# Wide attention and the ternary stage in another order, and the experts' second biases added as their results leave PSUM

## The diff under test

- Router: the matmuls that turn the gates and multiply them by b2, and the four additions to x, are gone. After its last two pieces of work TensorE gets 30 and 88 small matmuls on a constant.
- Experts: b2 comes as 256 more columns of each expert's second weights. ScalarE copies them to a buffer; the copy of the result out of PSUM leaves ScalarE and becomes an addition on VectorE, behind the third split of a tile and ahead of `flip_out`.
- Wide attention: GpSimd takes the root for the norm first; ScalarE and VectorE take the turned probabilities out ahead of the next batch's q; TensorE projects k and v after turning the probabilities.
- Ternary stage: two buffers for the normed rows, and statistics, norm, size and turning half a pair to a pair earlier.
- Also the place of one memset in an attention stage.

```diff
@@ attention, gpsimd
+            pool.memset(ones[:, :], 1.0).then_inc(set_up.sem, 1)
             if returns:
                 returns.ask(pool, 0)
             root(0)
             if returns:
                 returns.ask(pool, 1)
-            pool.memset(ones[:, :], 1.0).then_inc(set_up.sem, 1)
@@ router, vector
-            def add_bias(c):
-                dve.wait_ge(owed.sem, owed.at(c, 1))
-                for g in range(2):
-                    t = c * CK + 2 * g
-                    last = dve.tensor_tensor(kit.x[:, t:t + 2, :].rearrange("p t c -> p (t c)"), ps_bias(c, g),
-                                             kit.x[:, t:t + 2, :].rearrange("p t c -> p (t c)"), ALU.add)
-                last.then_inc(added.sem, 1)
-            for c in range(NCH):
-                add_bias(c)
@@ router, tensor
             turn_scores(NCH - 1)
-            pe.wait_ge(const_in.sem, const_in.at(0, 1))
-            turn_gates(0)
-            turn_gates(1)
-            owe(0)
+            warm(pe, kit, idle, 30)
             rank(NCH - 1)
-            owe(1)
-            turn_gates(2)
-            owe(2)
-            turn_gates(3)
-            owe(3)
+            warm(pe, kit, idle, 88)
@@ experts, scalar
-            def send(n):
-                act.wait_ge(down.sem, down.at(n, pairs))
-                if n >= 2:
-                    act.wait_ge(y_sent[n % 2].sem, y_sent[n % 2].at(n // 2 - 1, 1))
-                act.activation(y_out[n % 2][:, :], ps_y[n % 2][:, :, :].rearrange("p h c -> p (h c)"), ACT.Identity
-                               ).then_inc(summed.sem, 1)
+            def bring_bias(n):
+
+                act.wait_ge(summed.sem, summed.at(n - 2, 1))
+                act.activation(bias_down[n % 2][:, :], w_raw[n % 2][1][:, FT * C:FT * C + C], ACT.Identity
+                               ).then_inc(planted.sem, 1)
@@
                 rectify(n, 2)
-                if n:
-                    send(n - 1)
                 if more:
                     high(n + 1, 2)
                 rectify(n, 3)
                 if more:
                     high(n + 1, 3)
-            send(n_tiles - 1)
+                    bring_bias(n + 1)
@@ experts, vector
+            def send(n):
+                dve.wait_ge(down.sem, down.at(n, pairs))
+                dve.wait_ge(planted.sem, planted.at(n, 1))
+                if n >= 2:
+                    dve.wait_ge(y_sent[n % 2].sem, y_sent[n % 2].at(n // 2 - 1, 1))
+                dve.tensor_tensor(y_out[n % 2][:, :].rearrange("p (h c) -> p h c", h=2), ps_y[n % 2][:, :, :],
+                                  bias_down[n % 2][:, :].unsqueeze(1).broadcast_to([P, 2, C]), ALU.add
+                                  ).then_inc(summed.sem, 1)
@@
                 split(n, 2)
+                if n:
+                    send(n - 1)
                 if more:
                     flip_out(n + 1)
                     low(n + 1, 2)
@@ wide attention, gpsimd
             for b in range(B):
+                if b + 3 < B:
+                    root(b + 3)
+                if b + 1 < B:
+                    low_v(b + 1)
                 if b + 2 < B:
                     low_kv(b + 2)
-                if b + 1 < B:
-                    low_v(b + 1)
-                if b + 3 < B:
-                    root(b + 3)
@@ wide attention, scalar
                 weigh(b)
+                turn_out(b)
                 if b + 1 < B:
                     high(b + 1, 0)
-                turn_out(b)
-                if b + 1 < B:
                     high(b + 1, 1)
                     high_v(b + 1)
@@ wide attention, tensor
                 if b + 1 < B:
-                    project(b + 1)
+                    project_q(b + 1)
                 turn(b)
+                if b + 1 < B:
+                    project_kv(b + 1)
                 weigh(b)
@@ ternary, gpsimd
+            root(2)
             for n in range(NT):
-                ahead = n // 2 + 2
-                if n % 2 == 0 and ahead < pairs:
-                    root(ahead)
+                even = n % 2 == 0
+                if even and n // 2 + 3 < pairs:
+                    root(n // 2 + 3)
                 make_whole(n)
-                if n % 2 and ahead < pairs:
-                    rows_whole(ahead)
+                if even and n // 2 + 2 < pairs:
+                    rows_whole(n // 2 + 2)
@@ ternary, scalar
-                if n % 2 and ahead < pairs:
-                    round_rows(ahead)
-                if n % 2 == 0 and n and n // 2 + 1 < pairs:
+                if even and n // 2 + 2 < pairs:
+                    round_rows(n // 2 + 2)
+                if even and n and n // 2 + 1 < pairs:
                     flip_out(n // 2 + 1)
@@ ternary, vector
+            statistics(2)
+            norm(2)
             for n in range(NT):
-                ahead = n // 2 + 2
+                even = n % 2 == 0
                 hide(n)
-                if n % 2 == 0 and ahead < pairs:
-                    statistics(ahead)
+                if even and n // 2 + 3 < pairs:
+                    statistics(n // 2 + 3)
                 measure(n)
                 if n == 0:
                     plant(2)
-                if n % 2 and ahead < pairs:
-                    size(ahead)
-                    units(ahead)
+                if even and n // 2 + 2 < pairs:
+                    size(n // 2 + 2)
+                    units(n // 2 + 2)
                 if n > 1:
                     store(n - 2)
-                if n % 2 == 0 and ahead < pairs:
-                    norm(ahead)
+                if not even and n // 2 + 3 < pairs:
+                    norm(n // 2 + 3)
@@ ternary, tensor
-                if n % 2 == 0 and n and n // 2 + 1 < pairs:
-                    flip(n // 2 + 1)
+                if n % 2 and n // 2 + 2 < pairs:
+                    flip(n // 2 + 2)
```

More of the change, by code:

```diff
@@ L1461, in __init__ @@
         self.places = space.take("places", [P, NT, TOP], U32)
-        self.w_raw = [[space.take(f"w_raw_{n}{s}", [P, w]) for n, w in (("up", CT * FF + FT), ("down", FT * C))]
+        self.w_raw = [[space.take(f"w_raw_{n}{s}", [P, w]) for n, w in (("up", CT * FF + FT), ("down", FT * C + C))]
                       for s in range(2)]
+        self.bias_down = [space.take(f"bias_down{s}", [P, C]) for s in range(2)]
         at = space.free[0][0]
@@ L1505, in router @@
         tmp = [work.take(f"tmp{k}", [P, CK, E, E]) for k in range(2)]
-        gates_t = [work.take(f"gates_t{s}", [E, CHUNK]) for s in range(2)]
-        b2 = work.take("b2", [E, C])
         ps_y = ctx.enter_context(nc.psum_tensor(f"{tag}_ps_y", [P, CHUNK], F32))
@@ L1537, in router @@
         const_in = kit.counter("const_in")
[L1538 to L1541, removed]
         rows_in.begin(1)
@@ L1544, in router @@
         const_in.begin(1)
-        for s_ in (*x_here, turned, taken, owed, added):
+        for s_ in x_here:
             s_.begin(1)
@@ L1569, in those @@
             return slice(c * CK, (c + 1) * CK)
-        def ps_bias(c, g):
-            return ps_t[:, g, :] if c % 2 == 0 else (ps_h[2], ps_y)[g][:, :]
         @block.sync
@@ L1578, in _ @@
             sp.dma_start(kit.ctx_t[:, :], dram["ctx_t"]).then_inc(ctx_in.sem, 16)
-            sp.dma_start(b2[:, :], dram["b2"].rearrange("o (e c) -> (o e) c", e=E)).then_inc(const_in.sem, 16)
+            sp.dma_start(routing.bias_down[0][:, :], dram["w_down"][0:P, FT * C:FT * C + C]).then_inc(const_in.sem, 16)
             for c in range(NCH):
@@ L1586, in _ @@
             sp.wait_ge(ctx_in.sem, ctx_in.at(0, 1))
+            sp.wait_ge(const_in.sem, const_in.at(0, 1))
             sp.wait_ge(scattered.sem, scattered.at(0, TOP * NT))
@@ L1626, in grow @@
                 act.activation(grown_scores[:, :, :], scores[:, :, :], ACT.Exp).then_inc(grown.sem, 1)
[L1628 to L1632, removed]
             flip_out(0)
@@ L1647, in _ @@
                         grow(c - 1)
-            take_gates(0)
-            take_gates(1)
             grow(NCH - 1)
-            take_gates(2)
-            take_gates(3)
         @block.vector
@@ L1784, in _ @@
             gate(NCH - 1)
-            dve.wait_ge(const_in.sem, const_in.at(0, 1))
-            for c in range(NCH):
-                add_bias(c)
         @block.tensor
@@ L1832, in rank @@
                           ).then_inc(ranked.sem, 1)
[L1834 to L1851, removed]
             idle = ps_y[:, 0:P]
@@ L1886, in router @@
         s_.end(1)
-    for s_ in (turned, taken, owed, added, varied, rooted, normed, flipped, shaped, cut, up, bent, hid_cut, down, scored, gated, grown, summed,
+    for s_ in (varied, rooted, normed, flipped, shaped, cut, up, bent, hid_cut, down, scored, gated, grown, summed,
                ranked, put):
@@ L1909, in experts @@
         x_raw = routing.x_raw
+        bias_down = routing.bias_down
         y_out = [work.take(f"y_out{s}", [P, 2 * C]) for s in range(2)]
@@ L1947, in experts @@
         biased = kit.counter("varied")
```

(45 more changed lines are left out.)

## The program it belongs to

```python
# experts (layer 0), T = 2048 rows, 8 experts, the best two of each row
score = relu(xf @ rw1 + rb1) @ rw2 + rb2
gate = softmax(where(top2(score), score, -inf))
for e in range(8):
    h = relu(xf @ W1[e] + b1[e])
    y = h @ W2[e] + b2[e]
    out = out + gate[:, e:e + 1] * y

# wide attention (layer 3): one head of 256
q = query @ Wq + bq;  k = key @ Wk + bk;  v = value @ Wv + bv
out = softmax(q @ k.T) @ v

# ternary feed-forward (layer 3), activations rounded to 8 bits, weights to -1, 0, 1
gate = silu(bitlinear(x, w_gate));  up = bitlinear(x, w_up)
out = bitlinear(gate * up, w_down)
```

## The kernel as it stood

| what | value |
|---|---|
| time, median of 3 runs | 2573.76 us (2572.46 to 2575.99) |
| the profiled execution | 2581.01 us, its span 2578.9 us |
| TensorE, VectorE, ScalarE, GpSimd busy | 87%, 68%, 42%, 25% of the span |
| experts, 1040 to 1280 us | TensorE busy 231.74 of 240 us, VectorE 187.69, granted clock 1.00 |
| router's end, 974 to 1010 us | granted clock 0.57; the rows of the first expert tiles are asked for at 994.76 |
| wide attention, 2376 to 2466 us | TensorE busy 58.71 of 90 us, VectorE 49.64, granted clock 0.81 |
| ternary stage, 2476 to 2579 us | TensorE busy 66.12 of 103 us, VectorE 69.21, ScalarE 59.08, GpSimd 72.81, granted clock 0.79 |

### One profiled run, no edit

One profiled execution on the slowest core, in us unless ns is written; L12 is line 12 of the kernel. 1 busy time (PEld: TensorE's weight loads), 2 busy tenths in 40 slices (PEclk: granted clock), 3 DMA queues, 4 the chain that ended last, 5 costly groups with the idle time before them and its releaser, 6 DMA issues. The chain is left out here.

```text
span 2578.9 us, 49450 instructions
## 1 busy us (share of the span) xinstructions
PE 2242.0 (87%) x18724; PEld 1732.8 (67%) x18732; DVE 1740.8 (68%) x3228; ACT 1094.2 (42%) x1713; POOL 642.3 (25%) x719
## 2 busy tenths in 40 slices
PE   6999989799989988999968887999888888997666
PEld 4666679556668757999954555888845446887633
DVE  5777657566646476787747775677567776885576
ACT  3444445344435443666624442434234432222365
POOL 2334311122211153242133321001112220001156
PEclk9999989899989997999989998999899998998877
DMA  3101100000010223666311100000000000001000
GB/s 134 74 37 73 74 20 13 11 9 8 8 40 10 70 82 111 221 216 219 140 45 34 33 24 4 4 7 9 16 17 16 15 8 5 3 3 52 1 9 25
DMA packets 41906, 122.28 MB, mean 47 GB/s; under 512 B 5960, under 2 KB 21215, under 8 KB 33440
## 3 DMA queue, kind: packets, MB, share of 16 engines
q1 hardware_dynamic: 33168, 76.46, 8.5%
q0 software_dynamic: 8592, 43.85, 5.0%
HBM read 91.17 MB, written 29.10 MB: 47 GB/s over the span
## 5 line engine op out<-in xcount | busy, mean ns | idle before, releaser
L680 DVE TENSOR_REDUCE a_top<-a_ps_unit 128x4 f32<-128x1024 f32 x128 | 156.9, 1226 | 177.4 <-PE a_ps_unit L831 176.8
L549 ACT ACTIVATE b_probs<-b_ps_unit 128x1024 f32<-128x1024 f32 x128 | 131.2, 1025 | 277.1 <-PE b_ps_unit L849 276.2
L549 ACT ACTIVATE a_probs<-a_ps_unit 128x1024 f32<-128x1024 f32 x128 | 131.4, 1027 | 248.8 <-PE a_ps_unit L853 248.8
L680 DVE TENSOR_REDUCE b_top<-b_ps_unit 128x4 f32<-128x1024 f32 x128 | 156.9, 1226 | 102.5 <-PE b_ps_unit L831 102.3
L445 POOL TENSOR_TENSOR b_o_lo<-b_o_one,b_o_hi 128x256 fp32r<-128x256 f32 x64 | 46.5, 727 | 386.5 <-ACT b_o_hi L555 386.5
L849 PE MATMUL b_ps_unit<-b_qk 32*128 32x256 f32 x1024 | 92.4, 430 | 54.8 <-DVE b_top L680 37.1
L445 POOL TENSOR_TENSOR a_o_lo<-a_o_one,a_o_hi 128x256 fp32r<-128x256 f32 x64 | 47.2, 738 | 335.3 <-ACT a_o_hi L555 335.3
L849 PE MATMUL a_ps_unit<-a_qk 32*128 32x256 f32 x1024 | 92.2, 429 | 30.7 <-DVE a_top L680 18.3
L129 PE MATMUL experts_ps_h<-experts_x_t_hi,w_hi 128*128 128x256 f32 x368 | 108.4, 295 | 9.7 <-DVE experts_x_t_lo L2175 9.7
L701 DVE RECIPROCAL a_o_one<-a_ps_out 128x256 f32<-128x256 f32 x64 | 111.9, 1748 | 6.8 <-PE a_ps_out L887 5.7
L699 DVE RECIPROCAL b_o_one<-b_o_one 128x256 f32<-128x256 f32 x64 | 112.2, 1753 | 2.2
(11 more groups left out here) (539 smaller groups left out, 7577.1 us busy)
## 6 DMA issues: line engine op xcount, KB each, us to landing
regions<-a_zero SPq DMA_DIRECT2D x16, 1024.0 KB, 5.9
late_w_raw_up<-w_up SPq DMA_DIRECT2D x7, 1028.0 KB, 6.3
late_w_raw_down<-w_down SPq DMA_DIRECT2D x7, 1024.0 KB, 4.9
results<-experts_y_out SPq DMA_DIRECT2D x23, 256.0 KB, 4.2
raw<-w_f SPq DMA_DIRECT2D x32, 128.0 KB, 2.2
raw<-w_tree SPq DMA_DIRECT2D x16, 256.0 KB, 2.8
raw<-w_swiglu SPq DMA_DIRECT2D x16, 240.5 KB, 2.7
w_ternary<-w_ternary SPq DMA_DIRECT2D x1, 3072.0 KB, 11.5
```

The source lines that it names most:

```text
L549: act.activation(probs[t][:, :, :], ps_unit[:, :, S:2 * S], ACT.Exp, scale=scale).then_inc(exped.sem, 1)
L680: dve.tensor_reduce(top[:, i, :].rearrange("p (j r) -> p j r", r=32)[:, :, at_top], ps_unit[:, :, 0:S], AX.X, ALU.max).then_inc(maxed.sem, 1)
```

## Expected

It took TensorE to set the experts' pace, the late root to hold the wide attention, and GpSimd to be busiest in the ternary stage. 13 - 5 - 20 - 12 = -24 us gave 2550 us, range 2536 to 2567.

## Timing with the edit

Change in run time: -0.55%.

The kernel after takes 2559.0 us (median of 6 runs, 2550.03 to 2564.98), the kernel before 2572.61 us beside it (6 runs, 2569.01 to 2575.99). The ratio is 0.9945 with a 95% interval of 0.9926 to 0.9964: faster by 14 us, with 9 to 19 us inside the interval. The profiled execution of after spans 2563.1 us, that of before 2578.9 us.

What follows compares the result with a forecast made beforehand.

Steps and rivals of the forecast that it cites:

- Wide attention, forecast 20 us less: Wide attention: with GpSimd's root first, five intervals of 12.89 us with a norm each lose 4 us, -20 us.
- 8.9 us for a batch with a norm: Wide attention: with the root first, an interval with a norm takes 8.9 us, near the sum of VectorE's operations.
- Experts, forecast 13 us more: Experts: the bias addition on VectorE ahead of the low part lengthens each of 22 tiles by about 0.6 us, +13 us.
- Router's end, forecast 5 us less: Router's end: four additions go, saving 2 to 3 us, and warming matmuls spare slow ones; together -5 us.
- the warming matmuls should spare the first expert some slow ones: Router's end: small warming matmuls save the first expert some slow matmuls, counted within the -5 us there.
- Ternary stage, forecast 12 us less: Ternary stage: norming a pair ahead removes half to two thirds of GpSimd's 3.23 us idle per pair, 7 pairs, -12 us.

## Looking back

### Why the prediction was right in sum, and what it had wrong

The forecast was 2550 us, 24 us faster, with 2536 to 2567 as its range. Measured were 2559.0 us and a ratio of 0.9945, 14 us faster. The direction and the range held; the gain was a little over half of what was forecast, since two of the four terms were off.

The main cause of the gain is the wide attention, and in it the place of one small operation in GpSimd's program. The root for the norm took 0.70 us but stood behind the subtractions for the context and for v, the first of which waited for ScalarE (10.28 us of idle time on GpSimd), so it ended nearly 8 us after the variance was ready. VectorE idled 20.1 us for it in seven waits, five of them of 3.69 us, and the scores' maximum, the exponentials and TensorE's next transposes stood behind that norm. With the root moved ahead (and the two subtractions, for which no engine waited, exchanged), and nothing else changed, the waits fell to 1.6 us, the first and last of the eight batches' maxima lay 60.8 us apart in place of 81.0, and the kernel took 0.992 of its time before, 21 us less. The Trainium skill, "Perfetto Trace Analysis", section "Tensor Engine Instruction", states that ScalarE, VectorE and GpSimd are strictly first in, first out; the trace agrees: in each of the five batches with a wait of 3.69 us the root started as soon as the subtraction for v, begun 1.22 us before it, was through.

- **Wide attention, forecast 20 us less: right in what waited, near in size partly by luck.** Its stage is 24.4 us shorter in the traces, and with the whole new stage alone the kernel took 0.9915 of its time, 22 us less. The forecast put the new order on the three other engines at nothing, and the root's place alone gave the 20 us (20.2 in the trace); the other order gave 4.0 us when it stood alone. But the forecast took the whole gain for the end of the wait, 4 us in each of five batches. At an equal granted clock of 1.00 the way from one maximum to the next went from 11.55 to 8.61 us, 2.94 us; in three other batches the clock rose from 0.87 to 1.00 besides, for 1.3 us more each. Some 6 of the 20.2 us, an estimate, came with the clock, which the forecast did not have. Its 8.9 us for a batch with a norm was said to be near the sum of VectorE's operations; VectorE was busy for 7.06 us of such a batch in before, and a batch took 8.6 us with the root moved and 7.9 to 8.1 in after.
- **Experts, forecast 13 us more: right.** TensorE already waited for the low part of the next tile's rows, so an addition put ahead of it on VectorE lengthened each tile. The waits went from 9.7 to 22.4 us, and the 23 results lay 279.1 us apart in place of 267.3: 11.8 us more. Moved behind the low part, the same addition left 10.6 us of waits and 265.9 us, and the kernel took some 8 us less than after (2 to 15 by the intervals). This is the largest part of the gain that the change gave away.
- **Router's end, forecast 5 us less: wrong, its sign too.** This is the step that failed: "the warming matmuls should spare the first expert some slow ones", without a price for those matmuls themselves. The 88 of them took 19.01 us, 0.216 us each, and ended 6 us after the rows of the first expert had been asked for. The first matmul of the experts came 19.5 us behind the router's last rank matmul, and 15.7 to 16.6 us behind it in the five kernels with the old router: 3 to 4 us more in place of 5 less. Without the 88 it was 14.7 us, so that dropping the bias work itself was worth 1 to 2 us. That any matmul of 0.41 us in place of 0.28 was spared does not show in the traces: with the 88 the first expert had some 11 of them in one kernel and 23 in another, without the 88 about 17, and the first result came 28.3 and 30.3 us into the stage with them, 28.6 us without.
- **Ternary stage, forecast 12 us less: right in sign, three times too large, its mechanism right only in part.** With the new stage alone the kernel took 0.9984 of its time, 4 us less (0 to 8 by the interval), and at an equal granted clock of 0.90 the first and last of the sixteen roundings lay 86.0 us apart in place of 90.1. The forecast had GpSimd idle for 3.23 us in each pair, which was the longest such wait, because the rows of a pair are normed late, and let half to two thirds of it go; in fact its waits for ScalarE's rounding went at that clock from 20.2 us only to 17.1 us. What remains are waits of 0.3 to 2.5 us before twelve of the sixteen roundings. By the program, GpSimd's rounding needs ScalarE's, and that VectorE's measure of the same tile, a chain which norming the rows early does not shorten; that it is this chain which now sets the stage's length was not tested.

With the measured sizes, two from stages in the traces and two from whole kernels, the sum is 12 + 3 - 22 - 4 = -11 us, inside the measured 9 to 19 us of gain. What the larger transfers of the second weights (1152 KB in place of 1024) and the moved memset do was not tried; with the addition moved the experts' results lay as close as before, which leaves little for the transfers.

### What to carry to other kernels

Look in the trace for a small operation that ends another engine's idle time, and read when its input was ready: where that is several us earlier, it stands behind other work, or another wait, in its own in-order program, and can be tried further ahead. A shorter stage can bring another granted clock with it: before a gain is put down to the order alone, compare stretches at the same clock. Before work is handed to a less busy engine, look at what follows it there: an engine that is 78% busy, as VectorE was here, can still hold the one result that the limiting engine waits for, and the addition belongs behind that result. Work that only keeps an engine warm is work too: price it, and let it end before the next stage could start.

### What the hardware did that was not expected

Back-to-back small matmuls did not keep TensorE's clock up. The granted clock was 1.00 just before the router's end (976 to 980 us), and 0.50, which is 1.2 GHz, from 983 us on, through the rest of 30 and all 88 small matmuls, 19.01 us without a gap. It was at 1.00 again about 2.5 us after the first expert's own matmuls had begun at 1011.03 us. In the kernel without the 88, TensorE stood idle for 14.3 us, and the first expert's matmuls ran at the low level for about 3.7 us; in the kernel with the addition moved, which has the same 88, it was about 5 us. The Trainium skill, "TensorE: Matmul & The Clock Gate", section "Why this matters for your kernels", advises matmuls ahead of the work that is to be measured to warm the engine up. This trace does not agree: 19 us of small matmuls did not do so, and the measurement decides; why they left the clock low was not tried.

The time of a stretch with the same code differs by up to 11 us between single executions: the router's first rank matmul started between 915.5 and 926.3 us in five kernels. The distance of the experts' results in those five, where the granted clock was 1.00 in the stretch that was read, lay within 0.6 us (266.9 to 267.5). So a change of a few us is better read from the stage than from the total, and there at an equal granted clock: the old wide attention, whose clock was not at 1.00 throughout, took 81.0 us in one trace and 79.6 in another.
